# Adjacency attention on one core: the operands of three matmul products placed 64, 256 and 288 bytes off a 2 KB grid

**Profiler page.** The page is one execution under the profiler, slowest core; times in us unless marked ns, Lnnn a source line. Parts: engine busy times, 40 slices in busy tenths (PEclk is TensorE's granted clock), DMA queues, the critical chain, the costliest instruction groups (busy, mean ns, idle before and its releaser), DMA issues.

```text
span 2137.5 us, 29401 instructions
## 1 busy us (share of the span) xinstructions
PE 2121.4 (99%) x9296; PEld 1749.3 (82%) x9296; DVE 1645.4 (77%) x3793; ACT 781.3 (37%) x1415; POOL 628.0 (29%) x406
## 2 busy tenths in 40 slices
PE   7999999999999999999999999999999999999999
PEld 5888888888888888888888888888888888888887
DVE  5877887777887778787687887778777787777855
ACT  4243342423425233252433424334242342523421
POOL 3141422404224042430424314042240423404222
PEclk8999999999999999999999999999999999999999
DMA  6333233332232332323332333323333223233211
GB/s 138 84 88 90 44 110 63 98 79 59 99 79 79 79 81 82 73 79 93 84 89 49 96 81 90 87 46 111 59 98 79 59 99 79 79 79 82 76 40 59
DMA packets 215369, 172.02 MB, mean 80 GB/s; under 512 B 8432, under 2 KB 205040, under 8 KB 207216
## 3 DMA queue, kind: packets, MB, share of 16 engines
q1 hardware_dynamic: 212592, 169.64, 31.7%
q10 hardware_dynamic: 2688, 1.58, 0.3%
HBM read 137.63 MB, written 33.55 MB: 80 GB/s over the span
## 4 chain that ended last, share of the span: by engine, by line
PE 98%; DVE 1%; DMA 1%; SPq 0%; ACT 0%; issue 0%; POOL 0%; DVEq 0%
PE work L806 22%; PE work L808 22%; PE work L807 22%; PE o_ps L808 11%; PE o_ps L806 11%; PE o_ps L807 11%; DMA xn<-in_x_dram 1%; SPq L234 0%; PE o_ps L899 0%; DVE stats L512 0%; DVE prob L639 0%; DVE res L699 0%; DVE xn L592 0%; PE work L949 0%; PE work L952 0%
## 5 line engine op out<-in xcount | busy, mean ns | idle before, releaser
L727 DVE TENSOR_TENSOR prob<-e_sb,prob 128x512 f32<-128x512 f32 x256 | 223.0, 871 | 266.3 <-ACT e_sb L447 264.9
L806 PE MATMUL work<-hT_hi,uT_hi 128*128 128x512 f32 x1024 | 398.3, 389 | 0.0
L807 PE MATMUL work<-hT_lo,uT_hi 128*128 128x512 f32 x1024 | 398.3, 389 | 0.0
L808 PE MATMUL work<-hT_hi,uT_lo 128*128 128x512 f32 x1024 | 398.3, 389 | 0.0
L806 PE MATMUL o_ps<-v_hi,pT_hi 128*128 128x512 f32 x1024 | 398.3, 389 | 0.0
L807 PE MATMUL o_ps<-v_lo,pT_hi 128*128 128x512 f32 x1024 | 398.3, 389 | 0.0
L808 PE MATMUL o_ps<-v_hi,pT_lo 128*128 128x512 f32 x1024 | 398.3, 389 | 0.0
L351 POOL TENSOR_TENSOR prob_sum<-prob 128x512 f32<-128x512 f32 x32 | 41.5, 1298 | 1039.4 <-DVE prob L727 1039.4
L351 POOL TENSOR_TENSOR prob_sum<-prob_sum,prob 128x512 f32<-128x512 f32 x192 | 264.1, 1376 | 225.5 <-DVE prob L727 225.5
L447 ACT ACTIVATE e_sb<-work,s_col 128x512 f32<-128x512 f32 x256 | 175.7, 686 | 391.7 <-PE work L808 391.2
L670 DVE STREAM_TRANSPOSE prob<-adj_in 128x512 f32<-128x512 f32 x256 | 280.6, 1096 | 0.0
(11 more groups left out here) (87 smaller groups left out, 3043.3 us busy)
## 6 DMA issues: line engine op xcount, KB each, us to landing
adj_in<-in_adj_dram SPq DMA_DIRECT2D x256, 256.0 KB, 4.5
res<-in_x_dram SPq DMA_DIRECT2D x32, 1024.0 KB, 4.8
xn<-in_x_dram SPq DMA_DIRECT2D x126, 256.0 KB, 5.5
out_dram<-res SPq DMA_DIRECT2D x31, 1024.0 KB, 4.0
res<-in_L_gnn_Wv_w_dram SPq DMA_DIRECT2D x1, 1024.0 KB, 11.8
out_dram<-res SPq DMA_DIRECT2D x4, 256.0 KB, 2.7
adj_in<-in_L_gnn_Wk_w_dram SPq DMA_DIRECT2D x2, 256.0 KB, 6.9
xn<-in_x_dram ACTq DMA_DIRECT2D x2, 256.0 KB, 5.8
```

The costliest lines, as they stand in the source:

```text
L727: dve.tensor_tensor(prob[:, u % RING], e_sb[:, u % 2], prob[:, u % RING], ALU.mult).then_inc(prob_ready, 1)
L806: pe.matmul(out_ps, lhs_hi, rhs_hi, start=first, stop=False)
L807: pe.matmul(out_ps, lhs_hi, rhs_lo, start=False, stop=False)
L808: return pe.matmul(out_ps, lhs_lo, rhs_hi, start=False, stop=last)
```

**Starting point.**

| | before |
|---|---|
| time, median of 3 | 2139.25 us (2136.87 to 2142.26) |
| profiled execution, its own time | 2139.31 us |
| span of the profile | 2137.5 us |
| granted TensorE clock, mean | 0.997 |
| TensorE matmul busy | 2121.4 us, 99%, 9296 matmuls |
| TensorE weight load busy | 1749.3 us, 82% |
| VectorE busy | 1645.4 us, 77% |
| ScalarE busy | 781.3 us, 37% |
| GpSimd busy | 628.0 us, 29% |

**Computes.**

```python
h = relu(layernorm(x))                       # x: (16, 1024, 512)
query = h @ Wq.T + bq
keyt  = h @ Wk.T + bk
value = h @ Wv.T + bv
w = adj * exp(query @ keyt.T)                # adj: (16, 1024, 1024)
out = x + (w / w.sum(axis=2)) @ value
```

**Change tried.** The declarations of the operand tiles are put in another order, and three small unused tiles are declared between them. `mT`, `hT` and `pT` stay on multiples of 2 KB from `mT_hi`; `wvT` lies 64 bytes off that grid, `v` 256 bytes (64 and 192), and `uT` 288 bytes (256 and 32). All tiles declared behind them (`xn`, `res`, `adj_in`, `prob`, `e_sb`, ...) lie 288 bytes further on. No instruction, size, buffer or wait differs.

```diff
@@ -79,17 +79,19 @@
 
         mT_hi = sb("mT_hi", [P, CH, D], F32R)
         mT_lo = sb("mT_lo", [P, CH, D], F32R)
+        hT_hi = sb("hT_hi", [P, CH, N], F32R)
+        hT_lo = sb("hT_lo", [P, CH, N], F32R)
+        pT_hi = sb("pT_hi", [P, RING, BANK], F32R)
+        pT_lo = sb("pT_lo", [P, RING, BANK], F32R)
+        shift_64 = sb("shift_64", [P, 16])
         wvT_hi = sb("wvT_hi", [P, CH, D], F32R)
         wvT_lo = sb("wvT_lo", [P, CH, D], F32R)
-
-        hT_hi = sb("hT_hi", [P, CH, N], F32R)
-        hT_lo = sb("hT_lo", [P, CH, N], F32R)
+        shift_256 = sb("shift_256", [P, 48])
+        v_hi = sb("v_hi", [P, TILES, D], F32R)
+        v_lo = sb("v_lo", [P, TILES, D], F32R)
+        shift_288 = sb("shift_288", [P, 8])
         uT_hi = sb("uT_hi", [P, CH, N], F32R)
         uT_lo = sb("uT_lo", [P, CH, N], F32R)
-        v_hi = sb("v_hi", [P, TILES, D], F32R)
-        v_lo = sb("v_lo", [P, TILES, D], F32R)
-        pT_hi = sb("pT_hi", [P, RING, BANK], F32R)
-        pT_lo = sb("pT_lo", [P, RING, BANK], F32R)
 
         xn = sb("xn", [P, BLOCKS, P])
         res = sb("res", [P, TPH, D])
```

**Estimate beforehand.** The prediction took TensorE as the bound, busy 2121.4 of 2137.5 us and on 98% of the chain of waits. Its sum put 7680 matmuls with a moved operand at 0 ns each, 0 us: most likely 2139 us, range 2090 to 2149.

**After the run.** Change in run time: +1.2%.

| | before | after |
|---|---|---|
| time, median | 2140.76 us (2136.87 to 2142.49) | 2166.3 us (2164.8 to 2167.73) |
| ratio, 95% interval | | 1.0124 (1.0111 to 1.0136) |
| profiled execution, its own span | 2137.5 us | 2162.9 us |

The change costs 25.5 us. The prediction, 2139 us with a range to 2149, was wrong. Its likeliest outcome by words, "same" (0.6), holds if a change under 2% counts as none, but not for the reason given: the cost that it put at nothing is there and clear of the noise.

What follows compares the result with a forecast made beforehand.

Steps and rivals of the forecast that it cites:

- "same" (0.6): Whole kernel: the likeliest outcome, time unchanged, most likely 2139 us; chance 0.6.
- TensorE's pace is the bound, and the change can act through it: TensorE, busy 2121.4 of 2137.5 us: change acts only through distance between matmuls, or an engine that keeps TensorE waiting.
- 5 of 6 matmuls meet a moved operand, at 0 ns each: V 96, scores 192, weighted sums 192 of 576 matmuls per batch element, 7680 in all: cost 0 us.
- The weights start at every multiple of 512 bytes and no step stands out: Key and query slices, within 2 KB: steps of 0.226 to 0.227 us speak against banks wider than 512 bytes.
- The weight load has 39 ns of slack: Weight load ahead of each matmul: takes 188 ns of the 227, so about 39 ns is slack.
- A range up to 2149 us, 0.14 for slower: Whole kernel: upper end of the range around 2139 us; chance of slower 0.14.
- A range down to 2090 us, 0.26 for faster: Whole kernel: lower end of the range around 2139 us; chance of faster 0.26.

**Why the prediction was wrong.**

**The main cause.** The kernel is 1.2% slower because U's tiles, the weights of the score products, were put 288 bytes off the 2 KB grid on which their moving operand hT lies. A score matmul then starts on average 233 ns after the one before and not 226.7, and the switch to and from the weighted sums costs a little more. With U alone moved, the scores and weighted sums of a batch element took 88.40 us and not 87.04, 21.8 us over the 16 elements, and the kernel took 2161.18 us beside 2138.76. With U alone put back in the changed kernel it took 2143.99. The other 5 us of the change are V's product (229.1 ns a matmul, 3.7 us in all, with Wv's transposes 64 bytes off) and about 1 us in the first ten matmuls of U's product, which follow V's and start 232 ns apart before the old pace is back. Both were there with U put back too, and both were gone with U alone moved.

**It is the distance between tiles.** (The runs of this part each moved tiles and changed nothing else.) With every tile moved by 288 bytes the kernel took 2139.29 us beside 2138.76 and each stage kept its length to 0.01 us. So a tile's own boundary is not it. With hT and U moved together, V's and U's products, in which hT meets a tile left on the grid, went from 226.7 to 233.3 ns a matmul. A further 256 bytes change nothing: 32 bytes cost the scores what 288 do, and V 256 bytes off its weights pT costs nothing. The DMA writes and the other engines' tiles, 288 bytes off as well, are not it either: with U alone put back they stayed there, and the scores had their old pace.

Point by point:

- *TensorE's pace is the bound, and the change can act through it.* Right. Busy time grew by 23.3 of the 25.4 us of the span, and between 50 and 2100 us TensorE had no idle time before or after.
- *5 of 6 matmuls meet a moved operand, at 0 ns each.* This is the step that failed: the 0. The term measured 6.3 ns on the 3072 score matmuls (21.8 us with what the switches to and from the weighted sums cost), 2.4 ns on V's 1536 (3.7 us), and 0 on the weighted sums as such. The sum also had no term for the switch between products, which costs matmuls whose own operands lie alike.
- *The weights start at every multiple of 512 bytes and no step stands out, which speaks against banks wider than 512 bytes and says nothing of finer offsets.* Right as far as it goes, and 256 turned out free as well. The error was to put 0 into the sum for 32 and 64 bytes, on which the trace had nothing to say: all pairs of the kernel before lay at distances that are multiples of 512. A pace that is the same in all stages was read as a floor that offsets don't touch; it was the pace of one condition, seen 9216 times.
- *The weight load has 39 ns of slack.* Its length stayed 188 ns; but the slack protected nothing, since the loss appears as a longer idle time ahead of the loads (46 for 40 us over the 1024 loads of a group of scores).
- *A range up to 2149 us, 0.14 for slower.* The kernel did get slower, if by less than 2%, and the range was too narrow: it allowed 10 us of loss, the scores alone lost 21.8, and 2166.3 us lies 17 us above its end.
- *A range down to 2090 us, 0.26 for faster.* No run shows a gain. The fastest of the moved kernels took 2139.29 us beside 2138.76; of the offsets that ran, 32, 64 and 288 bytes cost (2159.66, 2163.98 and 2161.18 us with U alone moved), and 256 is even (87.04 us for scores and weighted sums with v there). Other offsets weren't tried.

Longer DMA work cost TensorE nothing: with DMA packets taking 35.6% of the span of the 16 DMA engines and not 31.7%, the scores and weighted sums took 87.04 us either way. The pace of TensorE's matmuls depends on where the weights and the moving operand lie to each other: 88.40 us for scores and weighted sums with U alone 288 bytes off, 87.04 with everything 288 bytes off. What in the chip makes it so, no run shows.

Open: which distance counts (that of the weights of a matmul from its own moving operand, or from that of the matmul before), why the price of a switch trails over five to ten matmuls, and why 64 bytes cost 2.4 ns in V's product and 6 to 7 in the scores. On the first there is a hint. With hT and U together 288 bytes off and pT and v on the grid, each matmul's own operands lie alike in scores and weighted sums, and yet the last step ahead of a switch takes 235 ns on average, after four steps of 226.7; there only the next matmul's weights lie elsewhere than the operand that streams. But with U alone 64 bytes off, that step from the weighted sums to the scores takes 226 on average, so it is no more than a hint. U was not put behind all large tiles on the grid either; that its offset costs, and not its far place, rests on two different places with the same price and on the scores' return to 226.7 ns with hT beside it there.

**What to carry to other kernels.**

Where back-to-back matmuls bound a kernel, look at where small tiles are declared among the large operands: here three of them, with another order of the operands, cost 1.2%, with no instruction changed and no idle time of TensorE to show it. Keep the weights and the moving operand of each product, and of products that alternate, at the same place modulo 256 bytes (in these runs 256 bytes between v and pT cost nothing, 226.7 ns a matmul, and 288 cost the scores what 32 do, 88.40 and 88.39 us; whether a distance of 128 or 192 bytes is free as well wasn't tried), put small or odd-sized tiles behind all of them, and read the pace from distances between starts, stage by stage. When a property is constant over the whole trace, the trace can't price a change of it; widen the range on that side or treat it as unknown, however steady the pace is.

**What the runs showed of the hardware.**

- TensorE's float32r matmul of 128x512 with a weight load of its own goes at 226.7 ns a piece at a granted clock of 1.00 when the tiles lie alike, and at 233 ns when the weights lie 32, 64 or 288 bytes off the moving operand. With the moving operand 64 bytes off the weights it goes at 229.1 ns, with 256 bytes at 226.7.
- The same 288 bytes on all tiles changed nothing: a ratio of 1.0001 (0.9992 to 1.0011).
- The effect outlasts its cause: after three of the switches from one pair of tiles to another, the next matmuls ran at 230 to 232 ns for five to ten steps and then fell back to 227, though their own operands lie alike: seven steps (1.61 us) after weighted sums on the grid (hT and U at 288), five (1.16 us) after scores with U alone at 64, ten (2.32 us) after V's product (the change).
- With the DMA's tiles 288 bytes off the grid the same 212592 packets took 35.6% and not 31.7% of the engines' span (U alone put back, and before), which cost the scores and weighted sums nothing: 87.04 us in both.
